# Graph layer on one core: three gathered pairs move to SP's row transfers, one to TensorE's selection, and the filters' bias is written by ScalarE

## Chip, cores and metric

The kernel runs on 1 core of one Trainium2 chip. The metric is the device time of one execution in microseconds (us), lower is better. Engines are named PE (TensorE), DVE (VectorE), ACT (ScalarE), POOL (GpSimd) and SP (SyncE).

## The reference, cut to what matters

```python
h = relu(layernorm(x))                       # 6250 nodes x 128
W = silu(dist_feat @ fw1 + fb1) @ fw2 + fb2  # one 128-wide filter for each of 206250 edges, from 50 features
y = silu(h @ aw1 + ab1) @ aw2 + ab2          # one 128-wide row for each node
agg = segment_sum(W * y[src], dst)           # edges are sorted by dst
out = x + h + silu(agg @ ow1 + ob1) @ ow2 + ob2
```

All is float32. The edges are sorted by their target node; their source nodes are random, so y[src] is a gather of 206250 rows of 512 bytes.

## The kernel before, in words

**Head.** The nodes are normalised and pushed through the two node matrices; the result y is written to a table in HBM (`node_table`), x + h to another (`residual`). This ends about 110 us into the execution. SP does nothing after that but one check of a count (line 354) that leads to an unused fallback.

**Pairs.** The edges are cut into 202 pairs of 1024 edges (8 tiles of 128; the last has 4). All engines run over the pairs in one written order, s = 0 to 201, each in its own function `pair(s)`, tied together by semaphores:

- PE: `filters(s, half)` makes W for 512 edges in a PSUM bank: a bias product (`bias_of`, line 1012, 512 columns in bf16, which opens the bank with start=True), then 4 products with fw2 (line 1080; each shows as two in the profile). Between the halves stands an occasional `job(s)`. Then `hidden(s + 2)` (line 1067) makes the hidden layer of the pair after next and signals `pe_turn`; then `pair_sums` (line 1132) adds a former pair into the sums per node; then `select(s)` (line 1123).
- ACT: `silu_hid(s + 2)` (line 499) once `pe_turn` is there; jobs; the issue of the loads of edge features (`features`, line 532, PART = 4 pairs to a load, in two buffers), of residual rows and of others.
- DVE: `one_hots(s)`; waits for `pe_turn` of pair s + 2; every seventh or eighth turn `marks`; `selectors(s + 1)` (line 851, one operation for each block); the message W * y[src] (line 816, signal `msg_done`); then two sums and a mask (lines 819 and 823), after which `red_done` frees the bank of W.
- POOL: for each pair of `MAIN_TURNS`, 8 indirect transfers of 128 rows each (line 434) from the table into one of XG = 3 buffers. The transfers of one pair wait for `msg_done` of the pair three main pairs earlier, which frees the buffer.

**Where rows come from.** 184 of 202 pairs have their rows gathered by POOL. Six (`EARLY_TURNS`) are computed anew from gathered x, in jobs. Twelve (`SEL_TURNS`) are selected by PE: the table is kept in SBUF as three bf16 parts, and for every half pair (512 edges) PE multiplies each of the 49 table tiles by 0/1 matrices that DVE writes (`selectors`), 49 * 4 * 3 = 588 products of 128 columns. They are spread over turns: a selected pair takes 15 turns, one half in 8 turns of 7, 6, 6, 6, 6, 6, 6, 6 blocks, the other in 7 turns of 7 blocks (12 products to a block: 84 or 72 products a turn). This fills turns 10 to 189.

`filters(s, 0)` waits for `red_done` of pair s - 2 (same bank), and each `hidden(s + 2)` for the activation of pair s + 1 and, after a job, for ACT's copy of its result.

Of the kernel before, what the change touches and what calls it, by code (L numbers as in the profile page):

```python
# [5 lines left out]
P = 128  # L6
F = 128
# [4 lines left out]
TPG = 4  # L12
GC = TPG * P
L = 2 * TPG
# [5 lines left out]
SETS = 4  # L20
PART = 4
EARLY_PAIRS = 6
# [24 lines left out]

SEL_PAIRS = 12
SEL_HALVES = 2 * SEL_PAIRS
SEL_FROM = 10  # L50
SEL_BLOCKS = ((7, 6, 6, 6, 6, 6, 6, 6), (7, 7, 7, 7, 7, 7, 7))
SEL_MOST = max(SEL_BLOCKS[0] + SEL_BLOCKS[1])
# [17 lines left out]


PIECES = [(i, min(8, NODE_TILES - i)) for i in range(0, NODE_TILES, 8)]
assert len(PIECES) + 2 < SEL_FROM


EARLY_TURNS = tuple(SEL_TURNS[r] + SEL_STEP // 2 + 3 for r in range(EARLY_PAIRS))
MAIN_TURNS = [s for s in range(PAIRS) if s not in EARLY_TURNS + SEL_TURNS]
assert len(MAIN_TURNS) == PAIRS - len(EARLY_TURNS + SEL_TURNS)
MAIN_OF = {s: i for i, s in enumerate(MAIN_TURNS)}
# [127 lines left out]

def gnn_layer(nc, x, e_src_t, src_t, sel_src_t, dst_t, attr_t, node_wts_t, wts_t, cols_t, rows_t, out):
    f32, i32, bf16, u8 = mybir.dt.float32, mybir.dt.int32, mybir.dt.bfloat16, mybir.dt.uint8
# [11 lines left out]
    with ExitStack() as ctx:  # L221
# [3 lines left out]
        def sem(name):  # L225
# [44 lines left out]


        e_x = sb("e_x", [P, EARLY_PAIRS * L, F])
        e_moments = sb("e_moments", [P, 4, EARLY_PAIRS * L])
# [7 lines left out]
        part_of = sb("part_of", [P, 2])  # L281


        spare = sb("spare", [P, max(3 * EDGE_TILES // 2 + 4 * PAIRS, SEL_MOST * GC)])
# [47 lines left out]
        gathered = [sem(f"gathered{s}") for s in range(XG)]  # L332
        half_gathered = [sem(f"half_gathered{i}") for i in range(2 * len(HALVED))]
        e_gathered = [sem(f"e_gathered{r}") for r in range(EARLY_PAIRS)]
# [3 lines left out]
        n_relu, job_made, job_taken, n_rows, last_l1, last_mid, last_l2, last_row = (  # L338
            sem(n) for n in ("n_relu", "job_made", "job_taken", "n_rows", "last_l1", "last_mid", "last_l2", "last_row"))
        s_resid, resid_back = sem("s_resid"), sem("resid_back")  # L340
# [18 lines left out]
        def _(sp):  # L359
# [17 lines left out]

            sp.wait_ge(s_hx, run(N_CHUNKS - 1))
            for c in range(N_CHUNKS):
                for first, g, n in transfers(c):  # L380
                    sp.dma_start(chunk_rows(resid, first, g, n), xs[:, first:first + g * n, :].rearrange("p (g t) f -> p g t f", g=g))\
                        .then_inc(s_resid, 16)
            sp.wait_ge(s_tab, 16 * (AHEAD + table_writes(N_CHUNKS - 1)))

            n = edges_left(sp)
            with sp.If(n > 0):
# [61 lines left out]
        def _(act):  # L448
# [51 lines left out]


            def job(s):
                kind, n = JOBS[s]
# [78 lines left out]
            def pair(s):  # L582
                transfers_of(s)
                for a in range(FILL) if s == 0 else ():
                    silu_hid(a)
                if s in JOBS:
                    job(s)
                if s + FILL < PAIRS:
                    silu_hid(s + FILL)
                if s in SEL_LAST:  # L590
                    h = SEL_LAST[s]
                    act.wait_ge(sel_summed, h + 1)
                    if h >= 2:
# [41 lines left out]
        def _(dve):  # L635
# [251 lines left out]
            def pair(s):  # L887
# [11 lines left out]
                if s in EARLY_OF:  # L899
                    r = EARLY_OF[s]  # L900
                    rows_of = e_x[:, r * L:(r + 1) * L, :]
                    dve.wait_ge(job_taken, job_done(("second", 2 * r + 1)))
                elif s in SEL_OF:
                    rows_of = sel_rows[:, :, :]
# [89 lines left out]
        def _(pe):  # L994
# [76 lines left out]
            def filters(s, half):  # L1071
                to = fil_ps[s % 2][:, GC * half:GC * half + GC]
                if half == 0:
                    pe.wait_ge(red_done, run(s, LAG))
                bias_of(to, 0, TPG)
                if half == 0:
                    pe.wait_ge(hid_done, run(s))
                for j in range(TPG):
                    at = slice(GC * half + j * P, GC * half + (j + 1) * P)
                    i = pe.matmul(to[:, j * P:(j + 1) * P], hid[:, s % 2, at], w["fw2_s"][:, :], start=False, stop=j == TPG - 1)  # L1080
                return i
# [166 lines left out]
```

## Time and profile before

| | us |
|---|---|
| runs (3) | 3104.38, 3093.74, 3083.56 (median 3093.74) |
| profiled execution, its own time | 3102.18 |
| its span, first to last instruction | 3100.3 |
| mean granted clock of PE | 0.798 of full |
| POOL gathers | 1468, 1390.1 us busy |
| PE selection products | 14112, 1144.0 us busy |

The span is 1.9 us shorter than the execution's own time. A line of the profile reads: start, duration, engine and line of the kernel, operation, out<-in, count, and in brackets the idle time of the engine before it with what ended it. "remote" is a semaphore update that comes at a moment when no instruction of the trace ends.

### The profile page before, as it was taken

To read this page: it belongs to the slowest core of one execution; us is meant where nothing else is said; L and a number is where in the kernel's file an instruction comes from. 1 tells how busy PE (TensorE), PEld (TensorE's weight loads), DVE (VectorE), ACT (ScalarE), POOL (GpSimd) and SP (SyncE) were. 2 spreads that over 40 slices of the span, in tenths; PEclk is the share of its full clock that TensorE was granted. 3 is DMA by queue.
4 is the path that set the end of the run, shared out by engine and by line. 5 is a ranking of instruction groups with operands and counts; after the bars stand their busy time and mean duration, and the time that the engine had idled before them with its cause. 6 is when DMAs were issued, how large, how long until landed. Compare 5 with 4: busy or idle time off the path is not lost.

```text
span 3100.3 us, 45063 instructions
## 1 busy us (share of the span) xinstructions
PE 2153.0 (69%) x19706; PEld 1762.4 (57%) x19897; DVE 1474.5 (48%) x2778; ACT 346.8 (11%) x418; POOL 1437.2 (46%) x1523
## 2 busy tenths in 40 slices
PE   3456667767677677777876777767777777677674
PEld 2334556656566565666665666655656566565553
DVE  5564434534454354445544454444545544445354
ACT  3221111111111100000100000001000000000010
POOL 5564543433443444434544443553544535445453
PEclk9667778887787788778887887888878888887776
DMA  4431111111121121111112121112112112112111
GB/s 132 145 97 48 51 47 55 54 48 40 52 65 40 53 64 49 55 54 57 55 47 65 46 68 47 55 55 64 54 49 68 55 44 69 53 50 68 47 56 45
DMA packets 76743, 183.16 MB, mean 59 GB/s; under 512 B 26816, under 2 KB 37184, under 8 KB 70144
## 3 DMA queue, kind: packets, MB, share of 16 engines
q0 software_dynamic: 48512, 99.45, 12.2%
q10 hardware_dynamic: 21648, 69.22, 6.7%
q1 hardware_dynamic: 6384, 11.58, 1.1%
q8 instruction: 157, 2.57, 0.3%
q14 instruction: 42, 0.34, 0.0%
HBM read 170.50 MB, written 9.63 MB: 58 GB/s over the span
## 4 chain that ended last, share of the span: by engine, by line
PE 57%; issue 21%; another core or an unknown queue 16%; DVE 4%; ACT 2%; DMA 0%; ACTq 0%; SPq 0%; DVEq 0%
PE banks L1123 31%; PE banks L1080 11%; PE banks L1067 8%; PE banks L1132 3%; PE banks L1012 1%; DVE sums L819 1%; ACT hid L499 1%; PE banks L1008 1%; DVE banks L823 1%; DVE banks L816 0%; PE banks L997 0%; PE banks L1003 0%; DVE stats L792 0%; PE banks L1019 0%
## 5 line engine op out<-in xcount | busy, mean ns | idle before, releaser
L434 POOL DMA_INDIRECT xg<-node_table,src x1468 | 1390.1, 947 | 1592.7 <-DVE banks L816 1168.0
L1123 PE MATMUL banks<-parts,spare 128*128 128x128 bf16 x14112 | 1144.0, 245 | 542.9 <-issue 540.2
L1123 PEld LDWEIGHTS banks<-parts,spare 128*128 128x128 bf16 x14112 | 1009.5, 112 | 675.5 <-issue 672.2
L851 DVE TENSOR_SCALAR spare<-sel_marks 128x512 bf16<-128x512 bf16 x1176 | 258.2, 289 | 1245.7 <-PE banks L1067 837.9
L1080 PE MATMUL banks<-wts,hid 128*128 128x128 f32 x3224 | 493.2, 297 | 72.3 <-issue 57.7
L1080 PEld LDWEIGHTS banks<-wts,hid 128*128 128x128 f32 x3224 | 483.8, 213 | 88.7 <-issue 70.9
L819 DVE TENSOR_REDUCE sums<-banks 128x128 f32<-128x1024 f32 (+1 forms) x408 | 494.0, 1211 | 13.6
L499 ACT ACTIVATE hid<-banks,cols 128x1024 f32<-128x1024 f32 x202 | 224.8, 1113 | 1762.7 <-remote 937.7
L1067 PE MATMUL banks<-attr,wts 50*128 50x512 f32 x806 | 274.5, 745 | 205.1 <-ACT hid L499 45.6
L816 DVE TENSOR_TENSOR banks<-banks,xg 128x1024 f32<-128x1024 f32 (+1 forms) x186 | 224.7, 1208 | 101.4 <-remote 77.5
L823 DVE TENSOR_TENSOR banks<-banks,other 128x1024 f32<-128x1024 f32 (+1 forms) x204 | 248.7, 1219 | 7.0
L1132 PEld LDWEIGHTS banks<-onehot,sums 128*128 128x128 f32 x816 | 124.1, 218 | 161.7 <-issue 154.9
L1067 PEld LDWEIGHTS banks<-attr,wts 50*128 50x128 f32 x806 | 73.4, 212 | 240.8 <-issue 185.4
L1132 PE MATMUL banks<-onehot,sums 128*128 128x88 f32 x816 | 153.4, 320 | 6.3 <-DVE sums L819 5.7
L1012 PE MATMUL banks<-bias_rows,ones_b 128*128 128x512 bf16 x238 | 99.6, 418 | 26.1 <-issue 15.0
L840 DVE TENSOR_SCALAR sel_hi<-sel_src 128x512 bf16<-128x512 uint8 x24 | 10.2, 426 | 188.7 <-PE banks L1067 108.7
L1012 PEld LDWEIGHTS banks<-bias_rows,ones_b 128*128 128x128 bf16 x429 | 47.6, 111 | 48.5 <-issue 28.6
L808 DVE SCALAR_TENSOR_TENSOR onehot<-iota,ends,onehot 128x88 f32<-128x88 f32 x202 | 62.5, 310 | 7.2
L422 POOL DMA_INDIRECT e_x<-in_x,e_src x48 | 46.0, 958 | 35.8 <-DVE res L716 19.5
L806 DVE TENSOR_SCALAR onehot<-iota,ends 128x88 f32<-128x88 f32 x202 | 52.3, 259 | 0.1
L1008 PE MATMUL banks<-node_wts,mid 128*128 128x128 f32 x194 | 31.6, 316 | 19.7 <-ACT mid L473 14.1
L1008 PEld LDWEIGHTS banks<-node_wts,mid 128*128 128x128 f32 x194 | 29.5, 225 | 23.7 <-ACT mid L473 18.2
(108 smaller groups left out, 446.6 us busy)
## 6 DMA issues: line engine op xcount, KB each, us to landing
attr<-in_attr ACTq DMA_DIRECT2D x50, 1024.0 KB
xg<-node_table,src POOLq DMA_INDIRECT x1468
sel_src<-in_sel_src ACTq DMA_DIRECT2D x24, 256.0 KB
hs<-node_table ACTq DMA_DIRECT2D x6, 512.0 KB
resid_s<-residual ACTq DMA_DIRECT2D x8, 256.0 KB
out<-res ACTq DMA_DIRECT2D x8, 256.0 KB, 2.1
parts<-in_x SPq DMA_DIRECT2D x3, 512.0 KB, 6.4
node_table<-res SPq DMA_DIRECT2D x3, 512.0 KB
```

The lines of the kernel that those rows point to most:

```text
L434: pool.indirect_dma_start(xg[:, i % XG, j, :], None, table[:, :], bass.IndirectOffsetOnAxis(ap=src[:, s * L + j:s * L + j + 1], axis=0))\
L499: act.activation(hid[:, s % 2, 0:n], hid_ps[:, 0:n], ACT.Silu, bias=cols[:, 0:1]).then_inc(hid_done, 1)
L816: dve.tensor_tensor(to, to, rows_of, ALU.mult).then_inc(signal, 1)
L819: return dve.reduce_sum(sums[:, at, m, :], of.rearrange("p j f -> p f j"), AX.X)
L823: dve.tensor_tensor(to, to, other[:, t:t + n].rearrange("p (j o) -> p j o", o=1).to_broadcast([P, n, F]), ALU.mult).then_inc(signal, 1)
L851: last = dve.tensor_scalar(sel_hot[:, s % 2, i, :], sel_marks[:, k % 2, :], float(k // 2 + 1), None, ALU.is_equal)
L1008: i = pe.matmul(to[:, j * P:(j + 1) * P], mid[:, j * P:(j + 1) * P], weights, start=opens, stop=opens or j == n_tiles - 1)
L1012: pe.matmul(to[:, 0:n_tiles * P], ones_b[:, :], bias_rows[:, kind, 0:n_tiles, :].rearrange("p j f -> p (j f)"), start=True, stop=False)
L1067: i = pe.matmul(hid_ps[:, GC * half:GC * half + GC], fw1_s[at, :], attr[at, cols_of], start=True, stop=True)
L1080: i = pe.matmul(to[:, j * P:(j + 1) * P], hid[:, s % 2, at], w["fw2_s"][:, :], start=False, stop=j == TPG - 1)
L1123: step = pe.matmul(sel_ps[:, at], sel_hot[:, s % 2, i, at], parts[:, m, k, :], start=False, stop=last)
L1132: i = pe.matmul(sum_ps[:, to:to + WIN], sums[:, at, m, :], onehot[:, s % OH_SETS, m, :], start=False, stop=stop and m == 1)
```

## The change

1. **Rows by SP.** Pairs 64, 125 and 184 (`ROW_TURNS`) leave POOL's list. SP loads 32 source indices at a time from SBUF into registers and issues one transfer of one 512-byte row for each: 1024 a pair, 3072 in all, in this order, from the end of the head on. The first pair's rows go to a tile of their own, the other two to places of `e_x` that pairs 35 and 49 have freed; four semaphores a pair count them, and DVE waits for all four before the message.
2. **Bias by ACT.** From pair 2 on, PE no longer makes the two bias products. ACT copies the bias row into both banks (one copy of 128 x 1024 in float32) after `silu_hid`, once `red_done` of pair s - 1 is there, and PE's `filters(s + 1)` waits for that copy (`bias_set`) in place of `red_done`.
3. **A thirteenth selected pair.** Both halves now take 7 turns of 7 blocks, so a selected pair takes 14 turns, and 13 of them fill turns 10 to 191. The seven turns in fifteen that had 72 products now have 84, as all have. `EARLY_TURNS` shift with them.
4. **PART = 3.** Edge features are loaded for 3 pairs at a time, not 4; this frees the room for `row_first`.

POOL's list falls from 184 to 180 pairs.

```diff
-PART = 4
+PART = 3
-SEL_PAIRS = 12
+SEL_PAIRS = 13
-SEL_BLOCKS = ((7, 6, 6, 6, 6, 6, 6, 6), (7, 7, 7, 7, 7, 7, 7))
+SEL_BLOCKS = ((7, 7, 7, 7, 7, 7, 7), (7, 7, 7, 7, 7, 7, 7))
+ROW_TURNS = (64, 125, 184)
+ROWS_AT_ONCE = 32
+ROW_SIGNALS = 4
...
+            sp.wait_ge(row_src_in, 16)
+            for m in range(ROW_PAIRS):
+                if m > 0:
+                    sp.wait_ge(msg_done, run(EARLY_TURNS[m - 1]))
+                for q in range(ROW_TILES[m] * P // ROWS_AT_ONCE):
+                    _, nodes = nc.values_load_multi_w_load_instructions(
+                        row_src[q:q + 1, m * ROWS_AT_ONCE:(m + 1) * ROWS_AT_ONCE], engines=[sp.engine], min_val=0, max_val=NODE_TILES * P - 1,
+                        skip_runtime_bounds_check_because="a source index is one of a node")
+                    for i, node in enumerate(nodes):
+                        p, j = divmod(q * ROWS_AT_ONCE + i, ROW_TILES[m])
+                        sp.dma_start(row_x(m)[p:p + 1, j, :], table[bass.ds(node, 1), :]).then_inc(row_in[m][q % ROW_SIGNALS], 16)
...
+            def bias_ahead(s):
+                act.wait_ge(red_done, run(s, LAG))
+                n = tiles_in(s)
+                act.copy(fil_ps[s % 2][:, 0:n * F].rearrange("p (j f) -> p j f", f=F), rows[:, 0:1, :].to_broadcast([P, n, F])).then_inc(bias_set, 1)
...
                 if s + FILL < PAIRS:
                     silu_hid(s + FILL)
+                if 2 <= s + 1 < PAIRS:
+                    bias_ahead(s + 1)
...
+                elif s in ROW_OF:
+                    m = ROW_OF[s]
+                    rows_of = row_x(m)
+                    for landed in row_in[m]:
+                        dve.wait_ge(landed, 16 * ROW_TILES[m] * P // ROW_SIGNALS)
...
             def filters(s, half):
-                if half == 0:
-                    pe.wait_ge(red_done, run(s, LAG))
-                bias_of(to, 0, TPG)
+                if s < 2:
+                    bias_of(to, 0, TPG)
+                elif half == 0:
+                    pe.wait_ge(bias_set, s - 1)
```

## Rows read from the trace of the kernel before

**Rows 1.** The page: engines, then the costliest groups (busy us, mean ns, idle before).

```profile
PE 2153.0 (69%) x19706; PEld 1762.4 (57%) x19897; DVE 1474.5 (48%) x2778; ACT 346.8 (11%) x418; POOL 1437.2 (46%) x1523
...
L434 POOL DMA_INDIRECT xg<-node_table,src x1468 | 1390.1, 947 | 1592.7 <-DVE banks L816 1168.0
L1123 PE MATMUL banks<-parts,spare 128*128 128x128 bf16 x14112 | 1144.0, 245 | 542.9 <-issue 540.2
```

**Rows 2.** Waits: who waited for whom, us in total, times, longest.

```profile
POOL xg L434 <- DVE banks L816: 1168.0, 147, 23.9
ACT hid L499 <- remote: 937.7, 82, 20.8
ACT hid L499 <- PE banks L1067: 746.7, 106, 25.2
```

**Rows 3.** Timeline, 1499 to 1518: pairs 91 and 92, one burst of gathers.

```profile
1500.69 0.94 POOL L434 DMA_INDIRECT xg<-node_table,src  x1 [5.50 <-DVE banks L816]
1501.94 0.94 POOL L434 DMA_INDIRECT xg<-node_table,src  x1 [0.30 <-issue]
...
1504.58 1.13 PE L1067 MATMUL banks<-attr,wts 50*128 50x512 f32 x4
...
1507.85 0.39 PE L1123 MATMUL banks<-parts,spare 128*128 128x128 bf16 x4 [0.50 <-issue]
...
1512.16 1.12 ACT L499 ACTIVATE hid<-banks,cols 128x1024 f32<-128x1024 f32 x1 [13.88 <-remote]
1512.16 1.30 DVE L851 TENSOR_SCALAR spare<-sel_marks 128x512 bf16<-128x512 bf16 x6 [7.44 <-remote]
...
1514.88 0.94 POOL L434 DMA_INDIRECT xg<-node_table,src  x1 [4.51 <-DVE banks L816]
```

**Rows 4.** Timeline, 1565 to 1592: pair 95 with no gather beside it.

```profile
1567.91 1.05 PE L1080 MATMUL banks<-wts,hid 128*128 128x128 f32 x8 [0.16 <-issue]
1568.80 0.38 PE L1012 MATMUL banks<-bias_rows,ones_b 128*128 128x512 bf16 x1
1569.01 1.05 PE L1080 MATMUL banks<-wts,hid 128*128 128x128 f32 x8
...
1571.17 1.11 ACT L499 ACTIVATE hid<-banks,cols 128x1024 f32<-128x1024 f32 x1 [24.68 <-PE banks L1067]
...
1574.09 0.94 POOL L434 DMA_INDIRECT xg<-node_table,src  x1 [12.85 <-DVE banks L816]
...
1576.48 1.05 PE L1080 MATMUL banks<-wts,hid 128*128 128x128 f32 x8
```

**Rows 5.** Timeline, 1409 to 1438: two bursts without a break.

```profile
1411.46 0.94 POOL L434 DMA_INDIRECT xg<-node_table,src  x1 [6.68 <-DVE banks L816]
...
1415.58 1.12 ACT L499 ACTIVATE hid<-banks,cols 128x1024 f32<-128x1024 f32 x1 [2.70 <-issue]
...
1430.51 0.94 POOL L434 DMA_INDIRECT xg<-node_table,src  x1 [0.30 <-issue]
...
1434.34 2.95 PE L1123 MATMUL banks<-parts,spare 128*128 128x128 bf16 x26 [0.44 <-issue]
```

**Rows 6.** Busy us (x instructions) by engine, PE clock, DMA share, GB/s.

```profile
1422.00:1434.00 12.00, 3.06 (x12) 1.07 (x11) 0.51 (x3) 0.00 (x0) 7.32 (x8) 0.50 0.20 51
...
1567.50:1576.50 9.00, 8.79 (x113) 8.03 (x113) 5.22 (x11) 1.11 (x1) 1.89 (x2) 0.98 0.46 119
```

**Rows 7.** SP's register load and register operation, line 354, ns.

```profile
L354 SPq TENSOR_LOAD <-n_left x1: 467/467/467, 110.1 to 110.1; - x1
L354 SPq FUSED_REGOPS  x1: 188/188/188, 110.6 to 110.6; - x1
```

**Rows 8.** Issues of transfers by a hardware queue: start, us in all.

```profile
95.27 0.79 SPq L374 DMA_DIRECT2D node_table<-res  x2
96.11 8.69 SPq L381 DMA_DIRECT2D residual<-parts  x9
...
1571.55 0.44 ACTq L532 DMA_DIRECT2D attr<-in_attr  x1
```

**Rows 9.** Timeline: the first product of pair 184's filters, and the end.

```profile
2879.05 1.05 PE L1080 MATMUL banks<-wts,hid 128*128 128x128 f32 x8
```

More of the change, by code:

```diff
@@ L69 @@
 assert max(SEL_TURNS) < PAIRS - 3
+ROW_TURNS = (64, 125, 184)
+ROW_TILES = (L, L, L)
+ROW_OF = {s: m for m, s in enumerate(ROW_TURNS)}
+ROW_PAIRS = len(ROW_TURNS)
+ROWS_AT_ONCE = 32
+ROW_SIGNALS = 4
 PIECES = [(i, min(8, NODE_TILES - i)) for i in range(0, NODE_TILES, 8)]
@@ L76 @@
 EARLY_TURNS = tuple(SEL_TURNS[r] + SEL_STEP // 2 + 3 for r in range(EARLY_PAIRS))
-MAIN_TURNS = [s for s in range(PAIRS) if s not in EARLY_TURNS + SEL_TURNS]
-assert len(MAIN_TURNS) == PAIRS - len(EARLY_TURNS + SEL_TURNS)
+MAIN_TURNS = [s for s in range(PAIRS) if s not in EARLY_TURNS + SEL_TURNS + ROW_TURNS]
+assert len(MAIN_TURNS) == PAIRS - len(EARLY_TURNS + SEL_TURNS + ROW_TURNS)
 MAIN_OF = {s: i for i, s in enumerate(MAIN_TURNS)}
@@ L205, in after, with gnn_layer @@
     return run(s + FILL)
-def gnn_layer(nc, x, e_src_t, src_t, sel_src_t, dst_t, attr_t, node_wts_t, wts_t, cols_t, rows_t, out):
+def gnn_layer(nc, x, e_src_t, src_t, sel_src_t, row_src_t, dst_t, attr_t, node_wts_t, wts_t, cols_t, rows_t, out):
     f32, i32, bf16, u8 = mybir.dt.float32, mybir.dt.int32, mybir.dt.bfloat16, mybir.dt.uint8
@@ L269, in gnn_layer @@
         onehot = sb("onehot", [P, OH_SETS, 2, WIN])
+        row_src = moments.rearrange("p m t -> p (m t)")[0:L * P // ROWS_AT_ONCE, 0:ROW_PAIRS * ROWS_AT_ONCE].bitcast(i32)
+        row_first = sb("row_first", [P, L, F])
         e_x = sb("e_x", [P, EARLY_PAIRS * L, F])
@@ L281, in gnn_layer, with row_x @@
         part_of = sb("part_of", [P, 2])
+        def row_x(m):
+            return row_first[:, :, :] if m == 0 else e_x[:, (m - 1) * L:m * L, :]
         spare = sb("spare", [P, max(3 * EDGE_TILES // 2 + 4 * PAIRS, SEL_MOST * GC)])
@@ L333, in gnn_layer @@
         half_gathered = [sem(f"half_gathered{i}") for i in range(2 * len(HALVED))]
+        row_src_in = sem("row_src_in")
+        row_in = [[sem(f"row_in{m}_{i}") for i in range(ROW_SIGNALS)] for m in range(ROW_PAIRS)]
         e_gathered = [sem(f"e_gathered{r}") for r in range(EARLY_PAIRS)]
@@ L337, in gnn_layer @@
                              "half_first", "half_masked", "half_red", "win_done", "group_done"))
-        n_relu, job_made, job_taken, n_rows, last_l1, last_mid, last_l2, last_row = (
-            sem(n) for n in ("n_relu", "job_made", "job_taken", "n_rows", "last_l1", "last_mid", "last_l2", "last_row"))
+        n_relu, job_made, bias_set, job_taken, n_rows, last_l1, last_mid, last_l2, last_row = (
+            sem(n) for n in ("n_relu", "job_made", "bias_set", "job_taken", "n_rows", "last_l1", "last_mid", "last_l2", "last_row"))
         s_resid, resid_back = sem("s_resid"), sem("resid_back")
@@ L378, in _ @@
             sp.wait_ge(s_hx, run(N_CHUNKS - 1))
+            sp.dma_start(row_src, row_src_t).then_inc(row_src_in, 16)
             for c in range(N_CHUNKS):
@@ L1079, in filters @@
                     at = slice(GC * half + j * P, GC * half + (j + 1) * P)
-                    i = pe.matmul(to[:, j * P:(j + 1) * P], hid[:, s % 2, at], w["fw2_s"][:, :], start=False, stop=j == TPG - 1)
+                    i = pe.matmul(to[:, j * P:(j + 1) * P], hid[:, s % 2, at], w["fw2_s"][:, :], start=False, stop=j == TPG - 1, skip_group_check=s >= 2)
                 return i
@@ L1229 @@
         "sel_src": np.ascontiguousarray(src_p[list(SEL_TURNS)].reshape(SEL_PAIRS, P, 2, TPG).transpose(0, 2, 3, 1).reshape(SEL_HALVES, GC)),
+        "row_src": np.ascontiguousarray(src_p[list(ROW_TURNS)].reshape(ROW_PAIRS, -1, ROWS_AT_ONCE).transpose(1, 0, 2).reshape(-1, ROW_PAIRS * ROWS_AT_ONCE)),
         "dst": np.ascontiguousarray(dst_p.transpose(1, 0, 2).reshape(P, EDGE_TILES)),
```

## The prediction

> **What bounds the kernel now.** I read the page first, then the waits, then the timeline of single pairs. On the page no engine is full: POOL's gathers are busy 1390.1 us and idle 1592.7 us before them, mostly waiting for DVE's message; PE's selection products idle 542.9 us on "issue", time in which they wait for nothing that the profile shows [rows 1]. 3100 us over 202 pairs is 15.3 us a pair. So the reader has to look for a loop, not for a full engine.
>
> The timeline shows it. Pair 95 has no gather beside it until its sums: from the first product of its filters to that of the next pair PE takes 1576.48 - 1567.91 = 8.57 us, with 84 selection products in it [rows 4]. That is PE's own pace. Beside a burst of gathers it looks otherwise [rows 3]. POOL starts 8 transfers at 1500.69, 1.25 us apart, 10.0 us in all. PE issues the hidden products at 1504.58 (1.13 us), and from 1507.85 on its selection products come a few at a time with idle time on "issue". ACT and DVE, which wait for the signal of those hidden products, both start at 1512.16, some 6.4 us after the products should have ended, and the wait is called "remote". So while POOL gathers, PE's signals are held back and its products trickle, until 11.5 us after the burst began. I call this the hold; its mechanism no row shows. After it DVE makes 6 selectors (1.30 us) and the message, which frees a buffer, and POOL begins the next burst at 1514.88. The loop is: burst, hold, selectors, message, burst, 14.19 us a gathered pair, and PE's 8.57 us fit into it.
>
> Where the hidden products end early in a burst they get through: in another stretch the burst starts at 1411.46 and ACT at 1415.58, 4.1 us later. Then the message comes during the burst, POOL adds a second one (last transfer at 1430.51), and PE stays held until 1434.34, 22.9 us [rows 5]. In the stretch 1422 to 1434 PE issues 12 matmuls at a granted clock of 0.50, the lower of its two levels, 1.2 GHz; beside pair 95 it is at 0.98 [rows 6]. Two pairs in 22.9 us of hold are no better than one by one, 2 * 11.5.
>
> How often is a pair held? ACT's activation was released by "remote" 82 times, by PE's hidden products at their own end 106 times [rows 2]. I take 82 of 188 pairs (44%) as governed by POOL's loop, and 106 (56%) by PE's pace. POOL waited for DVE 147 times, for 184 gathered pairs, so some 37 bursts follow without a break.
>
> **The change part by part,** against the profiled execution's 3102.2 us (8.4 us above the median of the three runs, and 1.9 above its span).
>
> *Four pairs fewer for POOL.* A pair whose rows come otherwise has no burst and no hold of its own: it costs 8.57 in place of 14.19 us. 4 * 5.6 = **-22 us**. If such a pair's burst was hidden anyway, 0; if it was one of a joined pair of bursts, half of 22.9 us against the same PE work, no more than 4 * 6.
>
> *The bias products.* Eight filter products start at 1567.91 at a spacing of 0.11 us; the bias product starts at 1568.80 and the next filter product at 1569.01 [rows 4]: 0.21 us, with its weight load 0.22, twice a pair: 0.44 us. On 200 pairs that is 88 us if PE's pace set every pair. In a held pair it is worth nothing, since the signal then comes with the end of the hold however early the products were issued. 106 * 0.44 = **-47 us**. Bounds 0 and -88.
>
> *More selection.* 13 * 2 * 588 = 15288 products against 14112, 1176 more: 84 turns get 12 more each, and two turns (190, 191) 84 each. PE's pace for one: 8.57 us less 3.66 for the rest leaves 4.9 us for 84, 0.058 us each [rows 4]; it is dearer at the lower clock. 84 * 12 * 0.058 = 58 us, of which 56% on the path: 33 us; the two new turns 10 us. DVE writes one selector more in those 84 turns, 1.30 / 6 = 0.22 us [rows 3], and there it stands in the loop of the held ones: 84 * 0.44 * 0.22 = 8 us. Sum **+51 us**, bounds +18 and +77.
>
> *ACT writes the bias.* One copy of 128 x 1024; the nearest row is its activation of that size, 1.12 us [rows 3]. ACT does it after `silu_hid(s + 2)`, and PE wants it at its next filters. In pair 95 the activation starts at 1571.17, so the copy would be done by 1573.5, and PE wants it at 1576: the selection products cover it. Its other condition, `red_done` of pair s - 1, is one that PE waited for already. What is queued behind the copy on ACT is the next job and the next activation, both of which wait for later products of PE. In the some 20 turns without selection nothing covers it: at most 1.1 us each, half of them under POOL's gathers: **+10 us**, bounds 0 and +25.
>
> *PART = 3.* The same bytes in 68 loads, not 51, at 0.44 us of issue on ACT's queue [rows 8]. The load for pair s + 3 is now issued two of PE's pairs before its use, at least 17 us; a load of 1 MB and all else took less than 9 us at 119 GB/s [rows 6]. Hidden: **0**. If not, up to some us at each of 68 loads, on PE's hidden products.
>
> *SP's rows.* A row costs SP the issue of one transfer (0.40 us by the pair at 95.27, 0.97 us each by the nine that pile up behind each other [rows 8]), a register operation for its address (0.19 us at most) and a thirty-second part of a register load (0.467 us for one value [rows 7]; 0.02 to 0.47 for a row, if 32 values take as long as one or each as long as that one). I take 0.40 + 0.19 + 0.1 = 0.7 us; bounds 0.5 and 1.6. SP begins at about 113 us. The last of 3072 rows must be there for pair 184, whose filters start at 2879 [rows 9], its message some 5 us later: (2884 - 113) / 3072 = **0.90 us a row** is the most that is free; for pairs 64 and 125 the same sum allows more. At 0.7 us SP is done at 2263 us. **0 us**; if the cover is gone, 31 us for each 0.01 us over 0.90.
>
> The Trainium skill, Runtime: NRT & Kernel Launch, section Instruction fetch mechanics, gives some 200 ns a register for bulk loads, from HBM. By it a row would come to 0.40 + 0.19 + 0.20 = 0.79 us, still under 0.90, an estimate; no run so far shows a load of 32.
>
> Sum: -22 - 47 + 51 + 10 = -8 us: 3094 for the profiled execution, and by the 8.4 us that it stands above the median **3085 us**.
>
> **Rivals.**
>
> *A. PE's pace sets more than the 106 pairs.* The 82 are those whose release no instruction explains; those before and after them are still PE's work, and at the lower clock a bias product and its spacing double. Then the bias is worth 88 us and the selection its full 1176 * 0.058 = 68: -22 - 88 + 68 = -42; if selection products go on hiding in the trickle, where PE issued them, and the bias shows in four fifths of the pairs, -22 - 70 + 33 = -59. Time about 3045. For it: PE is the busiest engine, 69% of the span [rows 1]. Against it: the 14.19 us loop has no PE work in it after 1504.58.
>
> *B. SP's rows come late.* It ends on the other side: DVE stands at pair 184, later all engines. At 1.0 us a row, 113 + 3072 + 218 (what now follows 2884) = 3403 us; it decides from 0.90 us. For it: the nine issues at 0.97 us each. Against: those move 0.5 MB apiece, a row 512 bytes.
>
> *C. Joined bursts.* With 0.44 us less ahead of them more hidden products end within 4.1 us of a burst's start, and get through. Each such case joins two bursts; PE then loses the some 5 us of full pace that every new burst leaves it. Ten more cases: +50, time 3135. Against: the new 84-product turns shift them the other way, by 12 * 0.058 = 0.7 us.
>
> *D. SP's transfers hold PE as POOL's do.* Then PE trickles for most of the first 2200 us: at 12 matmuls in 12 us [rows 6] the time would be hundreds of us longer, 3400 or more. For it: both feed the same 16 DMA engines. Against: the load of features issued at 1571.55 runs beside pair 96 and PE keeps its pace [rows 4 and 6].
>
> The Trainium skill bears on D, in DMA: Bandwidth & Descriptors, section SWDGE vs HWDGE vs iDMA: POOL's descriptors go through rings in SBUF, while those of SP and ACT never touch that path. By it D is out, and the sum stays; the row of the load beside pair 96 agrees, as far as one transfer can.
>
> **How the numbers follow.** Within 1% (31 us) is about what a measurement of this kernel can tell from no change. The forecast has 0.40, A 0.30, B 0.12, C 0.12, D 0.06. Of A 0.27 is faster by over 1%, and the forecast's lower edge adds 0.05: faster 0.32. C is half within 1% and half slower; B and D are slower: 0.06 + 0.12 + 0.06 = 0.24 slower. The rest, 0.44, is within 1%. The range: below, A's cases down to 3025; above, C and the forecast's upper bound (3085 + 26 of selection + 15 of ACT = 3126) up to 3150. B and D lie above it, 0.18.
>
> **What would show it.** Right: POOL's bursts still begin some 14.2 us apart beside held pairs; pairs 64, 125 and 184 have no burst and 8 to 9 us; SP's transfers 0.7 us apart, done by 2300 us; first filter products of a pair 8.1 to 8.3 us apart in free pairs; the counts of "remote" near 82. Wrong: SP issuing after 2880 us, or DVE waiting at pair 64 (B); fewer than 130 waits of POOL for DVE (C); PE's "issue" idle well over 543 us while POOL is idle (D); the free pairs well over 106 (A). Most of all the sum would be wrong if the hold were shorter or longer beside SP's transfers than beside none, which no row of before can tell.

## The result, and the profile after

The changed kernel takes 3301.35 us (median of 10 runs, 3284.73 to 3309.86), the kernel before on the same chip 3087.3 us (10 runs): a ratio of 1.069, 95% interval 1.066 to 1.072. That is 214 us slower; the forecast was 3085 us. The profiled execution took 3305.5 us, its span is 3303.7 us and PE's mean granted clock 0.776 of full (0.798 before).

The page of the changed kernel: engines; queues; the groups that answer to [rows 1]; ACT's new copy.

```profile
PE 2265.1 (69%) x20630; PEld 1845.9 (56%) x20676; DVE 1498.3 (45%) x2882; ACT 531.1 (16%) x620; POOL 1406.1 (43%) x1491
...
q1 hardware_dynamic: 12576, 13.17, 1.2%
...
L461 POOL DMA_INDIRECT xg<-node_table,src x1436 | 1359.2, 947 | 1829.7 <-DVE banks L850 1417.1
L1163 PE MATMUL banks<-parts,spare 128*128 128x128 bf16 x15288 | 1185.8, 242 | 516.5 <-issue 507.4
...
L1120 PE MATMUL banks<-wts,hid 128*128 128x128 f32 x3224 | 561.0, 323 | 254.9 <-issue 173.2
...
L532 ACT COPY banks<-rows 128x1024 f32<-128x1024 f32 x200 | 203.1, 1015 | 1.0 <-DVE sums L853 0.6
```

The change did what it says: POOL makes 1436 gathers instead of 1468, PE 15288 selection products. Yet POOL's idle time is 237 us longer than before, and the part of it that waits for DVE's message 249 us longer. SP's queue (q1) carries 12576 packets where it had 6384, and takes 1.2% of the DMA engines' time where it took 1.1%.

Who waited for whom, changed kernel (us in total, times, longest), against [rows 2]:

```profile
POOL xg L461 <- DVE banks L850: 1417.1, 154, 28.4
...
ACT hid L526 <- PE banks L1106: 1086.5, 135, 25.9
ACT hid L526 <- remote: 611.2, 56, 16.3
```

The activation now waits 1698 us for PE's hidden products, before 1684: no more in all, but by other releases. The reader should not stop here. The lost time shows when the turns are timed, from a pair's first filter product to that of the tenth pair after it (us, worked out from the two traces; every second ten is shown):

| turns from | 0 | 20 | 40 | 60 | 80 | 100 | 120 | 140 | 160 | 180 |
|---|---|---|---|---|---|---|---|---|---|---|
| before | 110 | 159 | 154 | 148 | 145 | 149 | 149 | 153 | 141 | 157 |
| after | 122 | 181 | 176 | 153 | 175 | 160 | 168 | 154 | 142 | 152 |

Over turns 0 to 139 the changed kernel loses 197 us, from 140 on 5 us. SP's last row is issued at 2240.9 us, in turn 128. So the time is lost while SP works. What happens then is seen in one burst; timeline of the changed kernel, 1258 to 1275, to be read against [rows 3]:

```profile
1258.87 17.28 SPq L411 DMA_DIRECT2D e_x<-node_table  x25
...
1259.92 0.94 POOL L461 DMA_INDIRECT xg<-node_table,src  x1 [22.38 <-DVE banks L850]
...
1262.10 1.22 PE L1120 MATMUL banks<-wts,hid 128*128 128x128 f32 x9
...
1263.56 0.27 PE L1120 MATMUL banks<-wts,hid 128*128 128x128 f32 x1 [0.24 <-issue]
...
1264.29 0.36 PE L1120 MATMUL banks<-wts,hid 128*128 128x128 f32 x1 [0.46 <-issue]
...
1265.70 0.37 PE L1120 MATMUL banks<-wts,hid 128*128 128x128 f32 x1 [1.05 <-issue]
1266.41 0.27 PE L1120 MATMUL banks<-wts,hid 128*128 128x128 f32 x1 [0.34 <-issue]
...
1270.67 2.58 PE L1106 MATMUL banks<-attr,wts 50*128 50x512 f32 x3 [0.40 <-issue]
...
1273.30 1.50 DVE L885 TENSOR_SCALAR spare<-sel_marks 128x512 bf16<-128x512 bf16 x7 [9.34 <-PE banks L1106]
1273.30 1.11 ACT L526 ACTIVATE hid<-banks,cols 128x1024 f32<-128x1024 f32 x1 [14.26 <-PE banks L1106]
```

PE begins to trickle 3.6 us after the burst's start, in the middle of the filter products, where it trickled after some 7 us before. The trickle catches the hidden products themselves, so ACT and DVE start 13.4 us after the burst's start instead of 11.5. These are two bursts; over all unbroken runs of 8 gathers from 300 to 2240 us, ACT's activation starts at a median of 15.0 us behind the run's start, before at 11.6, and from 2300 us on at 11.6 and 11.5. The starts 1263.56, 1264.29, 1265.70, 1266.41 lie one or two steps of 0.70 us apart. Over all bursts from 300 to 2240 us the first gap of over 0.55 us between two starts in PE's records comes at a median of 3.7 us behind the burst's start, before at 6.2; from 2300 us on, with SP done, at 6.1 again.

SP trickles as well. Its row instructions (line 411) from 1264 to 1272, in the hold, and from 1276 to 1284, at the start of the next burst; durations in ns, least/median/most:

```profile
L411 SPq MOVE e_x<-node_table x6: 9/332/700, 1263.5 to 1269.9; - x6
L411 SPq DMA_DIRECT2D e_x<-node_table x6: 3/4/224, 1264.2 to 1270.6; - x6
L411 SPq FUSED_REGOPS  x5: 5/13/706, 1264.2 to 1268.5; - x5
```

```profile
L411 SPq DMA_DIRECT2D e_x<-node_table x12: 3/225/700, 1275.9 to 1283.4; - x12
...
L411 SPq MOVE e_x<-node_table x12: 2/29/656, 1276.3 to 1283.5; - x12
```

A register move, 29 ns as a rule, takes up to 0.70 us there, the same step as PE's. I counted the instructions of all engines from a burst's start to PE's first gap: before 143 (132 of them PE's, none SP's), after 130 (102 PE's, 21 SP's). PE's weight loads are counted too. These are medians; from the tenth to the ninetieth percentile it is 103 to 157 before and 120 to 144 after, so the number is no sharp one. That gave two theories. **I, instructions:** in a burst of gathers all engines share an allowance of some 130 to 140 instructions and then one step of 0.70 us each, and SP's instructions take PE's places. **T, transfers:** SP's DMAs deepen the hold.

### The profile page after: what moved, and what is told of

The parts are those of the page before. It is cut to its first block, busy times and chain, and to the rows that moved or that the text cites. A ratio compares the mean times of both kernels' runs of the same rounds, so it can differ in the third digit from the quotient of the medians.

```text
span 3303.7 us, 56589 instructions
## 1 busy us (share of the span) xinstructions
PE 2265.1 (69%) x20630; PEld 1845.9 (56%) x20676; DVE 1498.3 (45%) x2882; ACT 531.1 (16%) x620; POOL 1406.1 (43%) x1491
## 3 DMA queue, kind: packets, MB, share of 16 engines
q1 hardware_dynamic: 12576, 13.17, 1.2%
## 4 chain that ended last, share of the span: by engine, by line
PE 58%; issue 23%; another core or an unknown queue 13%; ACT 3%; DVE 3%; DMA 0%; ACTq 0%; SPq 0%; DVEq 0%
PE banks L1163 31%; PE banks L1120 12%; PE banks L1106 8%; PE banks L1172 4%; ACT banks L532 1%; PE banks L1047 1%; ACT hid L526 1%; ACT hs L600 1%; DVE sums L853 1%; PE banks L1058 0%; PE banks L1132 0%; PE banks L1141 0%; DVE stats L736 0%; DVE banks L857 0%
## 5 line engine op out<-in xcount | busy, mean ns | idle before, releaser
L461 POOL DMA_INDIRECT xg<-node_table,src x1436 | 1359.2, 947 | 1829.7 <-DVE banks L850 1417.1
L1163 PE MATMUL banks<-parts,spare 128*128 128x128 bf16 x15288 | 1185.8, 242 | 516.5 <-issue 507.4
L1163 PEld LDWEIGHTS banks<-parts,spare 128*128 128x128 bf16 x15288 | 1077.3, 111 | 605.9 <-issue 602.4
L885 DVE TENSOR_SCALAR spare<-sel_marks 128x512 bf16<-128x512 bf16 x1274 | 277.1, 289 | 1373.5 <-PE banks L1106 1096.7
L1120 PE MATMUL banks<-wts,hid 128*128 128x128 f32 x3224 | 561.0, 323 | 254.9 <-issue 173.2
L1120 PEld LDWEIGHTS banks<-wts,hid 128*128 128x128 f32 x3224 | 497.8, 230 | 314.6 <-issue 229.7
L1106 PE MATMUL banks<-attr,wts 50*128 50x512 f32 x806 | 315.2, 795 | 122.9 <-ACT hT L538 31.2
L532 ACT COPY banks<-rows 128x1024 f32<-128x1024 f32 x200 | 203.1, 1015 | 1.0 <-DVE sums L853 0.6
L1106 PEld LDWEIGHTS banks<-attr,wts 50*128 50x128 f32 x806 | 86.3, 229 | 180.4 <-issue 166.1
L1172 PE MATMUL banks<-onehot,sums 128*128 128x88 f32 x816 | 163.2, 330 | 17.6 <-issue 11.1
```

The lines of the kernel that those rows point to most:

```text
L461: pool.indirect_dma_start(xg[:, i % XG, j, :], None, table[:, :], bass.IndirectOffsetOnAxis(ap=src[:, s * L + j:s * L + j + 1], axis=0))\
L532: act.copy(fil_ps[s % 2][:, 0:n * F].rearrange("p (j f) -> p j f", f=F), rows[:, 0:1, :].to_broadcast([P, n, F])).then_inc(bias_set, 1)
L885: last = dve.tensor_scalar(sel_hot[:, s % 2, i, :], sel_marks[:, k % 2, :], float(k // 2 + 1), None, ALU.is_equal)
L1106: i = pe.matmul(hid_ps[:, GC * half:GC * half + GC], fw1_s[at, :], attr[at, cols_of], start=True, stop=True)
L1163: step = pe.matmul(sel_ps[:, at], sel_hot[:, s % 2, i, at], parts[:, m, k, :], start=False, stop=last)
L1172: i = pe.matmul(sum_ps[:, to:to + WIN], sums[:, at, m, :], onehot[:, s % OH_SETS, m, :], start=False, stop=stop and m == 1)
```

## The experiments

Each ratio is to the kernel before in the same series of runs; its median was 3053 to 3101 us in the five series, named here by the first letter of their runs (d, e, f, g, h). Edits are cut to what matters.

### The change in parts

Four kernels: the change without the rows; the kernel before with the rows by SP only; with ACT's bias only; with the thirteenth selected pair only (PART = 3 in all). In the second and the fourth PE makes the bias products as before:

```diff
-ROW_TURNS = (64, 125, 184)
+ROW_TURNS = ()            # e1_no_rows; e3 and e4 also
-SEL_PAIRS = 13
+SEL_PAIRS = 12            # e2_rows_only, e3_bias_only
-pe.wait_ge(bias_set, s - 1)
+pe.wait_ge(red_done, run(s, LAG)); bias_of(to, 0, TPG)   # e2_rows_only, e4_sel_only
```

> The changed kernel without SP's rows: pairs 64, 125 and 184 are gathered by POOL again; bias by ACT, 13 selected pairs and 3 pairs to a load stay. Theory S (SP's 3072 transfers deepen the hold of PE beside POOL's gathers; they are on from 113 to about 2250 us, where the changed kernel loses time, and no longer): 3085 to 3125 us, within some 1% of before. Theory R (the rest, bias copies on ACT's queue or the denser selection, costs most of the 214 us): over 3220 us.

> Before with SP's three pairs of rows alone (and 3 pairs to a load, for the room): PE writes its bias, 12 selected pairs. Theory S: about +190 us, 3250 to 3300. Theory R: within 1% of before or faster by the 17 us of three pairs without a burst.

> Before with ACT's bias alone (and 3 pairs to a load). The prediction's own terms give -47 + 10 = -37 us. If the held pairs are more than the count of releases told, less: 0. If ACT's queue holds PE's filters (78 us of such waits in the trace of the changed kernel, 12 times): up to +60.

> Before with the thirteenth selected pair alone (and 3 pairs to a load). The prediction's own terms give +51 - 6 = +45 us. If the added products hide in the hold, +10; if PE's pace sets all pairs, +68 - 6 = +62.

| | us | ratio | interval |
|---|---|---|---|
| no rows | 3096.6 | 1.014 | 1.007 to 1.021 |
| rows only | 3202.5 | 1.050 | 1.043 to 1.058 |
| bias only | 3026.0 | 0.993 | 0.989 to 0.997 |
| selection only | 3091.9 | 1.014 | 1.007 to 1.021 |

The rows cost 5.0% alone (149 us by the medians, where I had expected about 190) and 5.4% on top of the rest. Bias by ACT gains 0.7% (21 us; 27 by the medians), the selection costs 1.4% (42 us; 39 by the medians). The bias alone is a little faster than both kernels of this study. Rows, bias and selection add up to 5.7% where the whole change shows 6.9%; most of the difference lies between bias and selection (0.7% by their sum, 1.4% together). The intervals, 0.4 to 0.8% to either side, cover that, so it may be nothing. PE waited for ACT's copy 12 times, 78 us in all, in the changed kernel.

### Instructions or transfers

```diff
+for s in range(138):                       # d1_sp_signals: no transfer at all
+    sp.wait_ge(msg_done, run(s))
+    for i in range(66):
+        sp.sem_inc(idle[s // 46], 1)
```
```diff
+    for i in range(22):                    # d2_fixed_rows: one instruction a row
+        sp.dma_start(row_first[p:p + 1, j, :], table[fixed:fixed + 1, :])...
```
```diff
+    sp.dma_start(row_first[p:p + 3, :, :], table[24 * s:24 * s + 24, :]...)   # d3_rows_in_one
```

> The kernel before with PART = 3, in which SP, in each of the first 138 turns, adds 1 to a semaphore of its own 66 times behind the wait for the messages of that turn (msg_done): 66 instructions a turn, as many as the rows by SP need (3 each, 22 a turn), and no transfer; SP then waits for the sums, which are its own. No row comes by SP. Theory I (instructions: while POOL gathers, the engines' instructions share one allowance of some 140 and then one step of 0.70 us each, so SP's take places of PE's): PE's first gap comes as early as with the rows (3.7 to 4.4 us behind a burst's start instead of 6.2) or earlier, and the time is 100 to 200 us over the kernel before, 3150 to 3250. Theory T (transfers: SP's DMAs deepen the hold, by their number or their bytes): no effect, 3055 to 3075, and PE's first gap stays at 6.2 us.

> The kernel before with PART = 3, in which SP writes 22 rows of the table, at addresses fixed in the program, into the tile of the first pair of rows in each of the first 139 turns, behind the wait for that turn's messages: 3,058 transfers of 512 bytes, as in the change, with one instruction each in place of three and no register loads. The rows aren't used. Theory I (instructions): a third of the instructions, so about a third of the 165 us that the rows cost by themselves (150 of the run with rows only, and 15 to 20 for the three pairs that POOL no longer gathered there): 3100 to 3130. Theory T (by number of transfers): all of it, 3200 to 3240.

> The kernel before with PART = 3, in which SP moves 24 rows of the table by one transfer of 12 KB in each of the first 126 turns: the same 3,024 rows and bytes as the change, in 126 instructions. The rows aren't used. Theory I: nothing, 3055 to 3075. Theory T by number of transfers: nothing either, if the number is that of instructions, and 3200 to 3240 if it is that of packets or bytes. So with the run of fixed rows it parts bytes and packets from issues.

| | SP a turn | us | ratio | interval | PE's first gap |
|---|---|---|---|---|---|
| signals | 66 instructions, no transfer | 3335.3 | 1.076 | 1.068 to 1.084 | 3.6 us |
| fixed rows | 22 instructions, 22 transfers | 3218.5 | 1.038 | 1.030 to 1.046 | 4.5 us |
| rows in one | 1 instruction, nearly the same bytes | 3102.1 | 1.001 | 0.998 to 1.005 | 6.1 us |

Theory T is out: with no transfer at all the loss, 234 us, is larger than the rows' (and than the 100 to 200 us that I had expected), and nearly the same bytes (3024 rows of 3072) in one transfer a turn cost nothing that shows. That kernel also has PART = 3, so the smaller loads cost nothing either. The signals show it in their own rows; SP's in the burst of 1257 (ns), then PE in it:

```profile
L404 SPq EVENT_SEMAPHORE  x35: 2/17/716, 1257.4 to 1264.2; - x35
```
```profile
1258.92 1.08 PE L1122 MATMUL banks<-wts,hid 128*128 128x128 f32 x2 [0.47 <-issue]
...
1262.50 1.09 PE L1122 MATMUL banks<-wts,hid 128*128 128x128 f32 x2 [1.03 <-issue]
```

35 additions to a semaphore, 17 ns each as a rule, take from 1257.4 to 1264.2, while PE goes through its filter products one or two at a time. My figure for the fixed rows was too low (a third of the rows' 165 us expected): a third of the instructions cost 117 us, seven tenths. They stand at the burst's start, where each brings the hold forward; the rows' own are spread over the turn. That this is why they weigh more is an inference, which the next section bears out for signals.

### Half the gathers

```diff
+if i >= XG and j >= TPG and s not in HALVED:
+    continue                               # d4_half_gathers: 4 of 8; DVE waits for 4 in place of 8
 pool.indirect_dma_start(xg[:, i % XG, j, :], None, table[:, :], ...)
```

> The kernel before with PART = 3, in which POOL gathers only the first 4 of the 8 tiles of a pair from the fourth pair on (the last two as before); the other 4 tiles keep the rows of earlier pairs, so these messages are computed from wrong rows. SP does nothing new. If the hold of PE belongs to the gathers of a burst (their number, or their packets), its first gap comes later or not at all, and a single burst's turn loses much of its 5 to 6 us: 106 pairs by 3 to 5.6 us, 2500 to 2750. If the hold comes of something else in the turn, 3055 to 3075 less what the shorter bursts give.

1936.15 us, ratio 0.624 (0.619 to 0.629), far below what I expected. The page of this kernel, the engines and the group that answers to PE's in [rows 1], and a burst at 1004.62:

```profile
PE 1722.3 (89%) x19706; PEld 1497.1 (77%) x19897; DVE 1473.4 (76%) x2778; ACT 347.0 (18%) x418; POOL 758.1 (39%) x807
...
L1160 PE MATMUL banks<-parts,spare 128*128 128x128 bf16 x14112 | 831.2, 221 | 3.0 <-issue 2.8
```
```profile
1004.62 0.94 POOL L461 DMA_INDIRECT xg<-node_table,src  x1 [5.99 <-DVE banks L848]
1005.46 1.13 PE L1104 MATMUL banks<-attr,wts 50*128 50x512 f32 x4
...
1006.63 1.11 ACT L526 ACTIVATE hid<-banks,cols 128x1024 f32<-128x1024 f32 x1 [2.70 <-PE banks L1104]
```

The wait on "issue" before the selection products falls from 540 us to 3 us, PE is busy 89% of the span, its granted clock 0.956. A burst of 4 gathers lasts 5 us and is over before the allowance is used up: all engines together start a median of 100 instructions in it. So the hold belongs to long bursts, or to many gathers in a turn. The 1165 us are the hold's and those of POOL's halved work together; the pauses below keep the work and take off most of the hold.

This gave a sharper theory, **Q:** while POOL gathers, what each instruction leaves behind, on whatever engine, goes into a common store. It empties by one place in 0.70 us, and soon when POOL rests. From the counts to PE's first gap, less one for each 0.70 us since the burst's start: 143 - 9 = 134 (before), 130 - 5 = 125 (after), 122 - 5 = 117 (signals), 136 - 7 = 129 (fixed rows). An estimate of 117 to 134 places.

### Where the instructions stand, and pauses in the bursts

```diff
-    sp.wait_ge(msg_done, run(s))
+    sp.wait_ge(gathered[i % XG], (i // XG + 1) * 16 * L)   # f1: behind the burst, 114 x 80 signals
```
```diff
-    for i in range(66):
+    for i in range(22):                                    # f2_22_signals, else as d1
```
```diff
+if j == TPG and s not in HALVED:                           # f3 (bias only), f4 (whole change)
+    pool.wait_ge(landed, 16 * (i // XG * L + j))
+if j == 0 and i > 0 and MAIN_TURNS[i - 1] not in HALVED:
+    pool.wait_ge(gathered[(i - 1) % XG], ((i - 1) // XG + 1) * 16 * L)
 pool.indirect_dma_start(xg[:, i % XG, j, :], None, table[:, :], ...)
```

> As the run of SP's signals, with as many instructions (114 times 80 = 9,120 against 138 times 66 = 9,108), but SP makes them when the eight gathers of a pair have landed, so behind a burst and not at its start. Theory Q (while POOL gathers, what the instructions of all engines leave behind fills a common store of 120 to 135 places that empties at one place in 0.70 us, and empties at once when POOL rests): only signals that fall into the second half of two joined bursts take places, so most of the cost goes: 3090 to 3160 where the signals at the burst's start gave 3335. Theory N (it is the number of SP's instructions in a turn, wherever they stand): 3300 to 3350 again.

> 22 signals by SP behind the wait for the messages in each of the first 138 turns, and no transfer: the instructions of the run of fixed rows without its transfers. Theory I or Q (only the instruction counts): the ratio of the fixed rows again, 1.03 to 1.045. If the transfer adds something of its own to its instruction: clearly less, 1.01 to 1.02.

> The kernel with ACT's bias alone, in which POOL waits after every 4 gathers until they have landed, so that no burst is longer than 4 (5 us), as in the run of half the gathers, but all 8 are gathered. Theory Q: the store empties in each pause, PE is hardly held (in the run of half the gathers it wasn't) and the turn of a gathered pair is POOL's own: 8 times 1.24 us and two pauses of 1 to 2 us, 12 to 14 us in place of 14.2, so 2700 to 3050, with PE's gaps of 0.70 us gone from most turns. Rival: the hold goes by the gathers' number in a turn, however they are spaced: the pauses only lengthen the burst, 3150 to 3400.

> The whole change, with the same pauses of POOL after every 4 gathers. Theory Q: without a full store SP's instructions take nothing from PE, so the rows by SP cost nothing any more and the time is that of the split bursts with ACT's bias alone, less the three pairs that POOL doesn't gather, plus the 35 to 45 us of the thirteenth selected pair: within 30 us of that run. Rival: SP's rows still cost their 150 us: 120 us or more over that run.

| | us | ratio | interval |
|---|---|---|---|
| f1, signals behind the bursts | 3117.3 | 1.018 | 1.010 to 1.026 |
| f2, 22 signals at the bursts' start | 3146.2 | 1.027 | 1.022 to 1.032 |
| f3, pauses, bias only | 2749.6 | 0.900 | 0.895 to 0.904 |
| f4, pauses, whole change | 2690.8 | 0.879 | 0.875 to 0.883 |

The same 9,100 signals cost 7.6% at a burst's start and 1.8% behind it: place decides, as Q has it. It also puts out another reading, that SP's longer program costs by being fetched: the instruction queue q14 moves 114 packets in both kernels, 42 in the kernel before. 22 signals without a transfer cost 2.7%, between the two ranges that I had given, and 22 transfers 3.8%. The instruction explains most; the two come from two series, which can differ by more than that (below), so whether a transfer adds a little stays open.

The pauses give 10% although they lengthen every burst. With them SP's rows no longer hurt: f4 is 59 us below f3 in the same series, where without pauses the same edits cost some 235 us over the bias alone (1.069 against 0.993, from two series). I had expected f3 and f4 within 30 us of each other. The rival that only the gathers' number in a turn counts is out, since f3 makes all 8. What is not parted is the rest from the landing: no kernel here pauses without awaiting it.

### Whose gain it is

> The kernel before (PART = 3) with POOL's pauses after every 4 gathers and nothing else. If the pauses alone bring the gain (theory Q): POOL's pace sets the end, 13.4 us a gathered pair as in the run of split bursts with ACT's bias, 2730 to 2790, and ACT's bias is worth nothing there (within 20 us of that run). Rival, in which the bias by ACT is part of the gain because PE sets the end: 2790 to 2830.

> The change with the pauses but without the rows by SP: ACT's bias, the thirteenth selected pair, POOL gathers the three pairs itself. Against the whole change with pauses (ratio 0.879) it parts the rows from the selected pair. Theory Q with POOL's pace: one pair fewer than the run of split bursts with ACT's bias alone, so 13 us below it (about 2735 where that gave 2750), and the three pairs by SP's rows are worth 3 times 13.4 = 40 us, so a ratio of 0.890 to 0.897. Rival, in which SP's rows still cost something: the ratio is 0.88 or less, no more than that of the whole change with pauses.

> The whole change with one pause a pair, after the fourth gather, and none between pairs: POOL's own turn is 8 times 1.24 us and one pause of some 2 us, 12 us in place of 13.4. Theory Q: where the pairs join, runs of 8 gathers come back (the second half of one pair and the first of the next), and with them the hold; the outcome is between, ratio 0.86 to 0.93 against the kernel before. If the pause between pairs does nothing: 179 pairs less 1.4 us each, a ratio near 0.80.

The edit of the third is f4's without its second `if`. Measured: kernel before with pauses 2724.3 us, 0.879 (0.875 to 0.883); the change without rows, with pauses, 2703.1 us, 0.872 (0.868 to 0.876); one pause a pair 2935.9 us, 0.949 (0.944 to 0.953).

The pauses alone bring the gain. The third kernel is the whole change, so its measure is the changed kernel without pauses: 1.069 with none, 0.949 with one pause a pair, 0.879 with all (f4). One pause thus gives nearly two thirds, though less than I had expected (0.86 to 0.93). Where pairs join, runs of 8 gathers come back: 84 single ones, besides 187 runs of 4. Gaps of 0.55 to 1.6 us between starts of PE's records count the hold over a whole trace: 1341 (1118 us) in the changed kernel, 1071 (856 us) with one pause, 344 (282 us) in f4; 1051 (864 us) in the kernel before, 202 (168 us) in f3. So the unbroken run of gathers is what matters. But 0.872 without rows against 0.879 with them fell into the rival's range and said that the rows are no gain, and those came from two series. All three in one series:

> The whole change with pauses after every 4 gathers, beside the two kernels below on one chip, since their ratios came from two chips on which the kernel before took 3063 and 3096 us. Theory Q with POOL's pace: the lowest of the three, four pairs of 13.4 us each below the kernel before with pauses, so about 40 to 55 us (1.5 to 2%).

> The change with pauses, without the rows by SP. Theory Q with POOL's pace: 35 to 45 us over the whole change with pauses. Rival, in which SP's instructions still take something: within 20 us of it, or below.

> The kernel before with pauses. Theory Q with POOL's pace: 10 to 20 us over the change without rows (one gathered pair), 50 us over the whole change with pauses. Rival: as near to the whole change as the two ratios from two chips were (0.879 each), within 10 us.

| with pauses | us | ratio | interval |
|---|---|---|---|
| whole change | 2671.6 | 0.875 | 0.870 to 0.879 |
| without rows | 2715.2 | 0.888 | 0.885 to 0.892 |
| kernel before | 2745.6 | 0.899 | 0.894 to 0.903 |

Here the three pairs by SP are worth 44 us (35 to 45 expected), and the rest of the change 30 us (10 to 20 expected), 17 more than one gathered pair (13.8, below); for the 17 I have no row. The two series had misled by more than the effect. The same kernel before with the same pauses gives 0.879 in g and 0.899 in h, with intervals that don't meet, though the record names one chip number for both: the kernel before took 3096 us in g and 3062 in h, and the kernels with pauses don't follow it. An interval here covers one series; between two, ratios can differ by 2 points, so only kernels of one series should be told apart finely. The whole change with pauses is the fastest of its series, 12.5% below the kernel before. What bounds it, by the chain that ended last and the waits:

```profile
POOL 34%; DMA 34%; issue 20%; PE 6%; another core or an unknown queue 2%; DVE 1%; ACT 1%; POOLq 0%; ACTq 0%; SPq 0%; DVEq 0%
```
```profile
DVE banks L854 <- DMA xg<-node_table,src: 906.7, 152, 11.5
POOL xg L465 <- DMA xg<-node_table,src: 832.7, 354, 5.1
```

And a stretch of its timeline, with SP's rows beside it:

```profile
1600.06 16.12 SPq L411 DMA_DIRECT2D e_x<-node_table  x28
...
1602.35 1.13 PE L1110 MATMUL banks<-attr,wts 50*128 50x512 f32 x4
...
1603.52 1.11 ACT L530 ACTIVATE hid<-banks,cols 128x1024 f32<-128x1024 f32 x1 [3.21 <-PE banks L1110]
...
1605.01 0.94 POOL L465 DMA_INDIRECT xg<-node_table,src  x1 [3.50 <-DMA xg<-node_table,src]
...
1611.33 1.23 DVE L854 TENSOR_TENSOR banks<-banks,xg 128x1024 f32<-128x1024 f32 x1 [10.03 <-DMA xg<-node_table,src]
1612.07 0.94 POOL L465 DMA_INDIRECT xg<-node_table,src  x1 [2.37 <-DMA xg<-node_table,src]
```

ACT starts right behind PE's hidden products (1602.35 + 1.13), as it should. PE still drops into steps of 0.70 us at the end of a group of four gathers beside SP (at 1608 to 1611), but the message waits for the gathers anyway: POOL sets the pace. From the first gather of one pair to that of the next it takes 13.8 us at the median (14.2 at the mean), so three pairs taken off POOL are worth about 3 * 13.8 = 41 us.

## Why the prediction was wrong, by its own steps

**The step that failed** is "SP's rows: 0 us". It asked only whether the rows come in time, and they do: 3072 rows from 109 to 2241 us are 0.69 us each, where the sum had 0.7 and the limit was 0.90. Rival B is refuted; DVE never stood for a row. That 0.69 meets 0.7 is luck: outside the runs of gathers a row takes 0.48 us at the mean, inside them 1.04, and the sum knew of no such stretching. The rows cost 149 us in the run of rows alone, net of what three pairs off POOL save there; with 5.6 us a pair for that, as in the sum, some 165 us, an estimate. They cost it through SP's three instructions a row, which take PE's places in the hold: the same number of signals without any transfer cost 234 us, and one transfer a turn cost nothing. The text had called the hold a thing whose mechanism no row shows, and then priced SP's work as if the mechanism were known not to touch SP. It did say that the sum would be wrong most of all if the hold were longer beside SP's transfers. That sentence deserved more than the 0.06 of rival D.

**Rival D** had the side and not the mechanism. SP's bytes as such hold nothing: nearly the same bytes by one instruction a turn gave 1.001. Its price, 3400 or more, assumed PE at the trickle all the time; the trickle only comes earlier in each burst. The argument against D, the feature load beside pair 96, was true and did not bear on it: that load is one instruction.

The Trainium skill, DMA: Bandwidth & Descriptors, section SWDGE vs HWDGE vs iDMA, on the strength of which D got 0.06, says that SP's and ACT's transfers do not go the way of POOL's descriptors. No run contradicts it, and the run of rows in one transfer agrees. It speaks of the way of the transfers alone and was no answer to the question, since what hurts needs no transfer.

**The other terms** had the right sign where a run shows one.
- Bias: -47 together with +10 for ACT's copy, so -37; measured -21 alone (0.993, interval -10 to -33 us). It was priced by 106 pairs at PE's pace, which is too many, as shown below. ACT's copy took 1.015 us, where the sum had 1.12.
- Selection +51, with the pair that leaves POOL -6, so +45; measured +42. It rests on the same 56% of pairs, so that it fits is in part luck.
- Without the rows these add to +8 by the sum; measured +44 together, -21 + 42 = +21 by the single runs. So some 36 us of the miss are not the rows'.
- PART = 3: 0, and nothing shows (1.001 in the run of rows in one transfer, which has it).
- A pair that leaves POOL, 5.6 us: no run shows it apart in a kernel without pauses.
- POOL's bursts were to begin 14.2 us apart beside held pairs. From a single burst of 8 to the next it is 15.2 us at the median before (300 to 2240 us) and 19.2 after. Of the three pairs taken off POOL, turns 64 and 184 took 8.2 and 7.7 us, turn 125 19.1.
- The free pairs' pace, the tenth percentile of all turns from 300 to 2240 us, fell from 8.7 to 8.2 us, as said (8.1 to 8.3). So outside the hold SP takes nothing from PE that shows.
- Rival C: POOL waited for DVE 154 times, not under 130. Rival A wanted 70 to 88 us of the bias alone, and it gave 21; the forecast's own 47 was already too much. Both the sum and rival A counted the 82 waits for "remote" as the held pairs. In the changed kernel they fell to 56 while the hold grew. Where the trickle catches the hidden products themselves, the profile names those, as at 1273.30 above, and already in the kernel before, where the burst began at 1259.15:

```profile
1273.68 1.11 ACT L499 ACTIVATE hid<-banks,cols 128x1024 f32<-128x1024 f32 x1 [2.26 <-PE banks L1067]
```

Of the 106 activations released by PE before, 24 have three or more of PE's 0.55 to 1.6 us gaps in the 8 us ahead of them, of the 135 after 71. So the 106 held held pairs too.

**Instruction costs.** The Trainium skill's 200 ns a register (Runtime: NRT & Kernel Launch, section Instruction fetch mechanics), from HBM, would have made a row 0.79 us, an estimate. Here a load of 32 values, from SBUF, took 2.16 us at the median, 0.07 us a value, and the row 0.69 us.

## What to carry to other kernels

While POOL issues a long run of indirect gathers, short instructions of an idle engine can be a cost. That is shown here for SP: 66 a turn at the start of a run cost 7.6%, behind it 1.8%. Count instructions, not only transfers and bytes, before giving work to an idle engine, and look where in the run they fall. Where PE shows gaps on "issue" at a fixed step beside a gather burst, first break the burst into short runs with a wait for their landing; here that was worth 10 to 12% for the kernel before and turned a change that lost 7% into one that gains. And when a mechanism is unknown, price the new work as inside it, not outside.

## What the runs showed of the hardware

In a run of 8 gathers (10 us) PE and SP go at full pace until some 120 to 145 instructions have started, counted over all engines from the run's start (medians of four kernels), and then in steps of 0.70 us until it ends. Register moves and semaphore additions count at least as much as products: in the run of signals 23 of SP's stand where 39 of PE's records are missing against the kernel before, some 4 of the 39 because the gap comes sooner. In runs of 4 gathers (5 us) with the landing awaited, some 3.2 us from the fourth gather's start to the next one's, such steps are few: 150 gaps in the kernel before with pauses (h3) against 1051 without. Beside SP's rows there are still 375 (h1).

What the store is that fills, no run told: its places are an estimate, and it empties in the pauses by inference from f1, f3 and g3, not by a reading. One rival for the whole hold stands untested: that it belongs to the recording of instructions, since the trace holds a record of each instruction. The 3301.35 us of the runs and the 3305.5 us of the profiled one can't put it out, as every execution on record comes with a span from first to last instruction and a granted clock, and so was recorded in some form. Whether SP's rows would cost anything, and pauses gain anything, where nothing is recorded stays open.
